# Moving the query scale out of the queries and into the softmax, with the attention turn reordered

### Which function is being tuned?

```python
q = h @ wq_comp @ wq_up
q = q.reshape(b, t, H, D).transpose(0, 2, 1, 3)
q = _rmsnorm(_apply_partial_rope(q, cos, sin), q_norm_w)
k = _rmsnorm(_apply_partial_rope(h @ wk, cos, sin), k_norm_w)
v = h @ wv
...
scores = jnp.einsum('bhtd,bsd->bhts', q, k) * scale
scores = jnp.where(mask[None, None], scores, jnp.asarray(-1e+30, h.dtype))
sink = jnp.broadcast_to(sink_logit[None, :, None, None], (b, H, t, 1))
probs = jax.nn.softmax(jnp.concatenate([scores, sink], axis=-1), axis=-1)
attn = jnp.einsum('bhts,bsd->bhtd', probs[..., :t], v)
x = attn.transpose(0, 2, 1, 3).reshape(b, t, G, H // G * D)
x = jnp.einsum('btgi,gio->btgo', x, out_w1).reshape(b, t, G * INTER)
return x @ out_w2
```

### What was edited?

The queries are no longer multiplied by their reciprocal norms. Since the norm of a query is one number for each token and head, and rotation keeps it, the scores of unnormalised queries are computed, and the number is applied to the row maxima and, as the scale operand of the exponential, to the scores. The reciprocal norms, which lie as tokens by heads, are brought to the layout of the scores by four small matmuls with the identity and a ScalarE copy (`rx`). The key of a tile is normalised by ScalarE alone, with a square that accumulates, a logarithm, an exponential and a scaled copy, before the queries are copied. The squares and their sums come after the rotation. On TensorE the transposes of the queries come before the second block's probabilities, and the scores of the next tile before the second block's attention; on GpSimd the rotation's product comes first, and half of one gather earlier. The orders of VectorE and ScalarE change with them.

```diff
-        ssq, rq = at(sm, NH + 1), at(sm + 20, NH + 1)
+        ssq, rq = at(sm, NH), at(sm + 20, NH)
+        rx = at(sm + 116, 2, PR)
+        ssk, rk = at(sm + 132, 1), at(sm + 133, 1)
...
+            gather(2, range(0, 4))
 
             for t in range(T):
-                pool.wait_ge(q_copied, 4 * t + 2)
+                pool.wait_ge(q_copied, 4 * t + 4)
+                pool.wait_ge(k_copied, t + 1)
                 if t >= 1:
-                    pool.wait_ge(rope_dve, 2 * t)
+                    pool.wait_ge(ssq_ready, t)
+                pool.tensor_tensor(tmp[:, :, 64:96], qk[:, :, 0:32], under(rope_s[:, t, 32:64], NH + 1), ALU.mult).then_inc(rope_pool, 1)
+                pool.wait_ge(rope_dve, 2 * t + 2)
                 pool.tensor_tensor(tmp[:, 0:NH // 2, :], qk[:, 0:NH // 2, :], qk[:, 0:NH // 2, :], ALU.mult).then_inc(sq_pool, 1)
                 if t == 0:
-                    gather(2)
-                pool.wait_ge(qn_ready, t + 1)
-                pool.tensor_tensor(tmp[:, :, 64:96], qk[:, :, 0:32], under(rope_s[:, t, 32:64], NH + 1), ALU.mult).then_inc(rope_pool, 1)
+                    gather(2, range(4, TOPK))
                 if t + 3 < T:
                     gather(t + 3)
...
                 for i in range(4 * half, 4 * half + 4):
                     act.activation(Pb[b % 2][:, i, :], bank[2 * (b % 2) + i // 4][:, (i % 4) * P:(i % 4 + 1) * P], ACT.Exp,
-                                   bias=mx[b % 2][:, i:i + 1], accum_out=den[b % 2][:, i:i + 1])
+                                   scale=rx[:, b % 2, i:i + 1], bias=mx[b % 2][:, i:i + 1], accum_out=den[b % 2][:, i:i + 1])
                 if half == 1:
...
                 if nxt < T:
-                    for i in range(4):
-                        act.wait_ge(q_mm, 4 * nxt + i + 1)
-                        if nxt >= 1 and i == 0:
-                            act.wait_ge(qT_mm, 5 * nxt)
-                        act.activation(qk[:, 4 * i:4 * i + 4, :].rearrange("p a b -> p (a b)"), bank[6 + i % 2][:, :],
-                                       ACT.Copy).then_inc(q_copied, 1)
                     act.wait_ge(kv_mm, nxt + 1)
-                    act.activation(qk[:, NH, :], bank[5][:, 0:P], ACT.Copy).then_inc(k_copied, 1)
+                    if nxt >= 1:
+                        act.wait_ge(qT_mm, 5 * nxt)
+                        act.wait_ge(sq_pool, nxt)
+                    link(act.activation(qk[:, NH, :], bank[5][:, 0:P], ACT.Square, accum_out=ssk))
+                    link(act.activation(rk, ssk, ACT.Ln, bias=eps6, scale=1.0 / P))
+                    link(act.activation(rk, rk, ACT.Exp, scale=-0.5))
+                    act.activation(qk[:, NH, :], bank[5][:, 0:P], ACT.Copy, scale=rk).then_inc(k_copied, 1)
                     if nxt >= 2:
                         act.wait_ge(av_mm, 2 * s)
                     act.activation(Vw[(2 * nxt + 1) % 4], bank[5][:, P:2 * P], ACT.Copy)
                     act.activation(Vw[(2 * nxt) % 4], bank[5][:, 2 * P:3 * P], ACT.Copy).then_inc(v_ready, 1)
-                    act.wait_ge(k_copied, nxt + 1)
-                    if nxt >= 1:
-                        act.wait_ge(rope_dve, 2 * nxt)
-                    act.activation(tmp[:, NH // 2:, :], qk[:, NH // 2:, :], ACT.Square).then_inc(sq_ready, 1)
-                if s == -1:
-                    act.wait_ge(mom_ready, 2)
-                    rsqrt(rs1, mv1[:, 1:2], 1.0, eps5, mom_rstd)
+                    for i in range(4):
+                        act.wait_ge(q_mm, 4 * nxt + i + 1)
+                        act.activation(qk[:, 4 * i:4 * i + 4, :].rearrange("p a b -> p (a b)"), bank[6 + i % 2][:, :],
+                                       ACT.Copy).then_inc(q_copied, 1)
                 if 0 <= s < T:
                     copy_probs_T(2 * s)
                     exp_block(2 * s + 1, 0)
-                if nxt < T:
-                    act.wait_ge(ssq_ready, nxt + 1)
-                    rsqrt(rq, ssq, 1.0 / P, eps6, rq_ready)
-                if 0 <= s < T:
                     exp_block(2 * s + 1, 1)
                 if done >= 0:
                     act.wait_ge(h4T_mm, done + 1)
                                    ACT.Copy).then_inc(h4T_ready, 1)
                 if 0 <= s < T:
                     copy_attended(2 * s)
-                    copy_probs_T(2 * s + 1)
-                    copy_attended(2 * s + 1)
                 if nxt < T:
                     for i in range(4):
...
                     act.wait_ge(qT_mm, 5 * nxt + 5)
                     act.activation(kT[:, WIN + nxt * P:WIN + (nxt + 1) * P], bank[7][:, 0:P], ACT.Copy, scale=wqk).then_inc(qT_ready, 1)
+                    act.wait_ge(rope_dve, 2 * nxt + 2)
+                    act.activation(tmp[:, NH // 2:NH, :], qk[:, NH // 2:NH, :], ACT.Square).then_inc(sq_ready, 1)
+                if 0 <= s < T:
+                    copy_probs_T(2 * s + 1)
+                if s == -1:
+                    act.wait_ge(mom_ready, 2)
+                    rsqrt(rs1, mv1[:, 1:2], 1.0, eps5, mom_rstd)
+                if nxt < T:
+                    act.wait_ge(ssq_ready, nxt + 1)
+                    rsqrt(rq, ssq, 1.0 / P, eps6, rq_ready)
+                if 0 <= s < T:
+                    copy_attended(2 * s + 1)
+                if nxt < T:
+                    act.wait_ge(rx_mm, nxt + 1)
+                    act.activation(rx.rearrange("p a b -> p (a b)"), bank[7][:, P:P + 2 * PR], ACT.Copy).then_inc(rx_ready, 1)
                 if s + 2 < T:
                     rows_T(s + 2)
...
                     ins = dve.tensor_reduce(m[:, 4 * i:4 * i + 4], bank[2 * (b % 2) + i][:, :].rearrange("p (a b) -> p a b", b=P), AX, ALU.max)
                 link(ins)
+                dve.wait_ge(rx_ready, b // 2 + 1)
+                link(dve.tensor_tensor(m, m, rx[:, b % 2, :], ALU.mult))
                 link(dve.tensor_tensor(m, m, sinks_s, ALU.max))
                 link(dve.tensor_scalar(m, m, -1.0, None, ALU.mult))
...
                     maxima(2 * s + 1)
                     over_sums(2 * s)
-                if s == -1:
-                    combine_moments(1)
-                elif s + 2 < T:
-                    norm_a(s + 2)
                 if done >= 0:
                     norm_4(done)
                 if nxt < T:
-                    dve.wait_ge(sq_pool, nxt + 1)
-                    dve.tensor_reduce(ssq[:, 0:NH // 2], tmp[:, 0:NH // 2, :], AX, ALU.add)
-                    dve.wait_ge(sq_ready, nxt + 1)
-                    dve.tensor_reduce(ssq[:, NH // 2:], tmp[:, NH // 2:, :], AX, ALU.add).then_inc(ssq_ready, 1)
-                    dve.wait_ge(rq_ready, nxt + 1)
-                    dve.tensor_tensor(qk, qk, over(rq, P), ALU.mult).then_inc(qn_ready, 1)
-                if 0 <= s < T:
-                    over_sums(2 * s + 1)
-                if nxt < T:
-                    dve.wait_ge(qn_ready, nxt + 1)
+                    dve.wait_ge(q_copied, 4 * nxt + 4)
+                    dve.wait_ge(k_copied, nxt + 1)
                     cos, sin = under(rope_s[:, nxt, 0:32], NH + 1), under(rope_s[:, nxt, 32:64], NH + 1)
...
                     dve.tensor_tensor(qk[:, :, 0:32], tmp[:, :, 0:32], tmp[:, :, 32:64], ALU.subtract)
                     dve.tensor_tensor(qk[:, :, 32:64], tmp[:, :, 64:96], tmp[:, :, 96:128], ALU.add).then_inc(rope_dve, 1)
+                if 0 <= s < T:
+                    over_sums(2 * s + 1)
                 if s == -1:
+                    combine_moments(1)
                     norm_a(1)
+                elif s + 2 < T:
+                    norm_a(s + 2)
+                if nxt < T:
+                    dve.wait_ge(sq_pool, nxt + 1)
+                    dve.tensor_reduce(ssq[:, 0:NH // 2], tmp[:, 0:NH // 2, :], AX, ALU.add)
+                    dve.wait_ge(sq_ready, nxt + 1)
+                    dve.tensor_reduce(ssq[:, NH // 2:], tmp[:, NH // 2:NH, :], AX, ALU.add).then_inc(ssq_ready, 1)
                 if 0 <= s - 2 < 4:
                     split_rows(s - 2, 1)
...
                 if nxt < T:
                     now = slice(WIN + nxt * P, WIN + (nxt + 1) * P)
-                    queries(nxt, 0)
-                    queries(nxt, 1)
                     if nxt >= 1:
                         pe.wait_ge(qT_ready, 5 * nxt)
+                    pe.wait_ge(rowsT_ready, 4 * T + nxt + 1)
                     for j in range(KC):
                         mm(bank[5][:, 0:2 * P], hT[:, j, now], wkv_s[:, j, :], start=j == 0, stop=j == KC - 1)
                     for j in range(KC):
                         ins = mm(bank[5][:, 2 * P:3 * P], hT[:, j, nxt * P:(nxt + 1) * P], wkv_s[:, j, P:2 * P], start=j == 0, stop=j == KC - 1)
                     ins.then_inc(kv_mm, 1)
-                    queries(nxt, 2)
-                    queries(nxt, 3)
+                    for i in range(4):
+                        queries(nxt, i)
                 if 0 <= s < T:
                     if nxt < T:
...
                 if last >= 0:
                     project_out(last, range(5, 11))
```

(42 more changed lines are left out.)

### What does the profiler show before the change?

How to read it: one execution, slowest core, us unless ns; L and a number is a source line. 1 busy time by engine, 2 the same in 40 slices (tenths; PEclk the granted TensorE clock), 3 DMA queues, 4 the chain that set the end, 5 groups by cost and what they waited for, 6 DMA issues and landing times.

```text
span 756.2 us, 9069 instructions
## 1 busy us (share of the span) xinstructions
PE 585.9 (77%) x3013; PEld 431.4 (57%) x3028; DVE 465.3 (62%) x973; ACT 290.7 (38%) x911; POOL 266.8 (35%) x305
## 2 busy tenths in 40 slices
PE   2996999871376638852768989889887899998996
PEld 0553777650244325622555656656665678887885
DVE  5638466737854435076668897898685355745444
ACT  2653555521133324313636657456564421110110
POOL 1226417777422211558353451511010335620000
PEclk9998999965587778865879999999999999999999
DMA  8600236421389986412130522400000000000000
GB/s 310 274 1 0 69 111 216 161 87 46 98 266 300 259 284 248 133 55 77 34 57 5 53 37 21 55 1 0 1 1 1 0 1 1 1 1 28 1 1 28
DMA packets 26735, 62.80 MB, mean 83 GB/s; under 512 B 5828, under 2 KB 9202, under 8 KB 26113
## 3 DMA queue, kind: packets, MB, share of 16 engines
q1 hardware_dynamic: 17984, 41.23, 17.0%
q0 software_dynamic: 8704, 21.00, 11.2%
HBM read 48.56 MB, written 17.83 MB: 88 GB/s over the span
## 4 chain that ended last, share of the span: by engine, by line
PE 51%; DVE 20%; DMA 10%; issue 8%; ACT 6%; POOL 4%; SPq 0%; POOLq 0%; DVEq 0%; ACTq 0%
PE bank L1098 45%; DMA arena<-in_usc 4%; POOL arena L412 2%; ACT arena L612 2%; DMA arena<-in_dsc 2%; DVE arena L1048 2%; DVE arena L1007 2%; PE bank L1448 2%; PE bank L1330 2%; POOL expert_in L385 1%; DVE arena L962 1%; DMA arena<-in_gsc 1%; ACT arena L630 1%; DMA expert_out<-arena 1%; DMA arena<-in_wmod 1%
## 5 line engine op out<-in xcount | busy, mean ns | idle before, releaser
L1098 PE MATMUL bank<-arena 128*128 128x256 f32 (+10 forms) x1769 | 382.9, 400 | 35.3 <-DMA arena<-in_wmod 8.7
L1098 PEld LDWEIGHTS bank<-arena 128*128 128x128 f32 (+4 forms) x1784 | 253.6, 190 | 125.2 <-issue 76.2
L412 POOL DMA_INDIRECT arena<-expert_out,arena x64 | 75.7, 1183 | 18.8 <-issue 18.5
L385 POOL DMA_INDIRECT expert_in<-arena x64 | 64.3, 1005 | 46.7 <-DVE arena L851 28.1
L710 ACT ACTIVATE arena<-bank 128x512 f32<-128x512 f32 x32 | 19.2, 599 | 114.0 <-PE bank L1098 114.0
L1079 DVE TENSOR_TENSOR arena<-arena,bank 128x512 f32<-128x512 f32 x32 | 22.0, 687 | 57.7 <-ACT arena L710 57.7
L612 ACT ACTIVATE arena<-bank,arena 128x128 f32<-128x128 f32 x128 | 45.4, 385 | 25.7 <-DVE arena L1000 25.7
L1098 PE MATMUL bank<-h_hi,gu_hi 128*128 128x512 f32 x128 | 51.6, 403 | 0.5 <-ACT arena L713 0.5
L1098 PE MATMUL bank<-h_low,gu_hi 128*128 128x512 f32 x128 | 51.2, 400 | 0.0
L438 POOL TENSOR_TENSOR low<-arena,gu_hi 128x128 fp32r<-128x128 f32 x64 | 29.6, 494 | 60.4 <-DVE dn_hi L1011 60.4
L1098 PE MATMUL bank<-h_hi,low 128*128 128x512 f32 x128 | 50.6, 395 | 0.0
(11 more groups left out here) (198 smaller groups left out, 1003.7 us busy)
## 6 DMA issues: line engine op xcount, KB each, us to landing
arena<-in_wgu SPq DMA_DIRECT2D x32, 384.0 KB, 5.8
arena<-in_wd SPq DMA_DIRECT2D x32, 192.0 KB, 11.8
expert_in<-arena SPq DMA_DIRECT2D x1, 4096.0 KB, 23.8
arena<-expert_in POOLq DMA_DIRECT2D x16, 256.0 KB, 7.8
expert_out<-arena POOLq DMA_DIRECT2D x16, 256.0 KB, 7.3
arena<-in_w SPq DMA_DIRECT2D x1, 2048.0 KB, 9.7
arena<-in_wmod SPq DMA_DIRECT2D x1, 1536.0 KB, 15.3
arena<-in_w_in SPq DMA_DIRECT2D x1, 1288.0 KB, 9.4
```

The lines of the kernel that those rows point to most:

```text
L385: pool.indirect_dma_start(xin, bass.IndirectOffsetOnAxis(scatter8[:, t, k:k + 1], 0), h[:, t, :], None, bounds_check=SLOTS - 1, oob_is_err ...
L412: pool.indirect_dma_start(gath[t % 2][:, k, :], None, yex, bass.IndirectOffsetOnAxis(gather8[:, t, k:k + 1], 0), bounds_check=SLOTS - 1, o ...
L1098: return pe.matmul(o, lhsT, rhs, start=start, stop=stop, **kw)
```

### What were the times without the change?

| | before |
|---|---|
| median of 3 runs | 757.25 us (754.89 to 757.29) |
| profiled execution, its own time | 758.31 us |
| its span | 756.2 us |
| PE busy | 585.9 us (77%) |
| DVE busy | 465.3 us (62%) |
| ACT busy | 290.7 us (38%) |
| POOL busy | 266.8 us (35%) |
| chain that ended last | PE 51%, DVE 20%, DMA 10%, issue 8%, ACT 6%, POOL 4% |

### Did it help?

Slower: a run takes 2.8% more time than it did.

The changed kernel takes 777.63 us (median of 10, 775.69 to 780.14) against 756.46 us of the kernel before (median of 10): the ratio is 1.028, 95% interval 1.0258 to 1.0301. It is slower by 21 us, and outside the forecast range.

What follows compares the result with a forecast made beforehand. The prediction took the attention loop of VectorE, ScalarE and TensorE, with VectorE nearly full, as the bound. A full turn summed to 31.8 us against 31.2, all turns and both ends to about +2: 759 us, range 748 to 767.

Steps and rivals of the forecast that it cites:

- The structure of the loop: Attention loop: VectorE, ScalarE and TensorE pass round in turns of 31.2 us; the multiplication's saving is spent again, 31.8 us.
- VectorE nearly full in a turn: Attention loop: VectorE was said to have little slack, idling only 1.55 us before the next row maxima.
- maxima to the last query copy: Start of a full turn: queries copied 8.2 us after its start before the change, now at 10.3 us.
- transposition and projection on TensorE: Full turn, from the query copies on: TensorE's transposition and projection take 7.8 us, as in the old order.
- query transposes and their copies: Full turn, after the projection: transposes and copies take 3.5 us, as in the old order.
- late square and sum: Full turn: ScalarE's late square and VectorE's sum of it, each over 1024 columns, cost 2.4 us.
- split, combination, residual: Last term of a full turn: row split, expert combination and residual take 7.8 us.
- the seven turns together: Attention loop: -3.4 us for the first turn, +1.6 second, +0.6 for each of three full ones, -1.4 sixth, +1.9 seventh.
- The rival that the prediction named: Attention loop: GpSimd's squares hold VectorE up about 1.5 us in each of seven turns, near 769 us; no separate chance.

### Why was the prediction wrong?

**The main cause.** The change leaves TensorE without work for 2.1 to 4.1 us in each of the seven turns of the attention loop that make queries (a turn is one pass over a tile of 128 tokens), 23.2 us in all, because ScalarE comes to its first query copy later and TensorE comes to the query matmuls earlier. Behind that wait TensorE's granted clock is 0.50 (1.2 GHz) for 6.5 us in five of these turns and 0.57 and 0.59 in the other two, and what it does there lies on the chain: in the turn from 492.12 us two query matmuls take 3.75 us where they take 1.95 at full clock, and eight transposes 1.97 us where they take 1.09. With eight matmuls whose result nobody reads put into each wait the clock stayed at 1.00 in five turns, and the changed kernel went from 777.63 us to 758.58 us, from 1.028 to 1.0054 of the kernel before (1.0018 to 1.0089). That is some 17 of the 21 us. The Trainium skill, page "TensorE: Matmul & The Clock Gate", section "What's actually happening", says that a gate halves the array's clock when the engine has been idle and that activity releases it. The trace agrees: the granted clock went from 1.00 before the wait to 0.50 after it.

**The structure of the loop was right.** The prediction said that a turn would run from the maxima through the query copies, TensorE's transposition and projection, the late squares and their sum, and then VectorE's combination and residual, and that the time saved on the multiplication would be spent again there. The chain of the changed kernel runs that way. The prediction called VectorE nearly full in a turn; it was busy for 26.8 of 31.2 us, and TensorE for 27.1, so VectorE was not the fuller of the two.

**The step that failed is the use of durations from the old order for TensorE's work in the new one.** The prediction added up a full turn from five terms, 31.8 us together, and put a wait of TensorE and its price at nothing. The turn from 492.12 to 526.48 us took 34.4; the last column is the turn from 483.20 us of the run with the unread matmuls:

| term | forecast, us | measured, us | with the unread matmuls, us |
|---|---|---|---|
| maxima to the last query copy | 10.3 | 12.4 (to 504.5) | 10.6 |
| transposition and projection on TensorE | 7.8 | 9.2 (to 513.7) | 7.7 |
| query transposes and their copies | 3.5 | 3.0 | 3.0 |
| late square and sum | 2.4 | 2.2 | 2.2 |
| split, combination, residual | 7.8 | 7.6 | 7.6 |
| the turn | 31.8 | 34.4 | 31.0 |

The first two terms are off by 3.5 us, and the slow clock is in both; the first also holds 0.7 us of dearer exponentials. The prediction moved ScalarE's query copies later and the scores earlier, but did not ask what TensorE would do in between. The kernel before already showed the price: its TensorE idled for 2.77 us in mid-turn for VectorE's probabilities, and the 7.1 us behind that ran at 0.76. For the seven turns together the forecast was 0.5 us more than before; the profiles show 20.0 us more, and 2.8 us more with the unread matmuls.

With the clock kept the kernel measured 758.58 us, against a forecast of 759. That they are so close is partly luck: the run still holds the dearer exponentials, which the forecast had left out, and the forecast's last three terms were too long by 0.9 us a turn.

**A cost was left out.** The exponential was priced as before, although its scale is now one number for each partition, read from memory: 471 ns where it was 385. Eight in a row make 0.7 us a block. The Trainium skill, page "ScalarE: Activation LUTs", section "What ACT_TABLE_LOAD costs", gives about 93 ns for each such operand, and the trace, with 86 ns, agrees. On the whole kernel, with the unread matmuls in the wait, a constant scale (which leaves the query norms out of the exponentials) measured 753.77 us, 0.9969 of the kernel before (0.9938 to 1.0001), where the operand measured 1.0054: some 6 us. With both the slow clock and the operand taken away, nothing is left of the 21 us. Without the unread matmuls the constant scale did not bring these 6 us: three of four executions took 776 to 779 us, as with the operand, and one took 764.

**The rival that the prediction named was the wrong one.** It feared that GpSimd's squares, now behind the rotation, would hold VectorE up for about 1.5 us a turn and bring the time to 769 us. They ran from 509.16 to 511.05 us, while VectorE waited for ScalarE's exponentials until 511.30; the normalisations of probabilities took 1.22 us throughout, where one in each turn before took 2.1. What became slower instead was one product of the rotation on VectorE, which now runs beside GpSimd's own product from 504.60 on (1.85 us in each of seven turns where the kernel before took 0.71). That GpSimd holds it up is likely, but no run shows it; in the turn read it lies away from the chain.

**The combination was not the main cause either.** With the combination moved ahead of the rotation the kernel still took 771.11 us (1.0198, 1.0138 to 1.0258); in the turn read, TensorE's projection then ended it.

**Open** is what decides how long the clock stays low after a wait (the last section has two cases that differ), and why one execution in four with the constant scale was 12 us shorter; its lower-clock share was smaller (mean 0.869 against 0.853 to 0.862), but it left no trace.

### What carries over to other kernels?

When work is reordered, look not only at what leaves the chain but at where TensorE then has nothing to do: a wait that seems free, because another engine is behind, can be paid in the matmuls after it. Durations of matmuls taken from the old order hold only if the clock in that stretch holds, so read the granted clock by stretches beside the wait. Moving a factor into an operand of an instruction that is issued 128 times was not free (86 ns each); price one instruction first.

### What did the runs show that was not expected?

The length of a wait alone does not tell what it costs in clock. In turn 6 of the changed kernel a wait of 2.14 us was followed by 6.5 us at 0.50. In the kernel before, a longer one of 2.77 us in turn 2 was followed by eight transposes at full speed, 1.06 us, though the 7.1 us behind the wait ran at 0.76 in the mean; the same wait in turn 5 was followed by transposes of 1.94 us:

```profile
443.75 1.06 PE L1330 MATMUL bank<-arena 128*128 128x128 f32 x8 [2.77 <-DVE arena L1007]
537.40 1.94 PE L1330 MATMUL bank<-arena 128*128 128x128 f32 x8 [2.77 <-DVE arena L1007]
```

And adding eight matmuls of no use in each of seven turns made a kernel faster by 17 us, measured against the kernel before in each series.
